# Softmax weights in ten transposed blocks, normalisation halves joined on GpSimd, and a new order of work in a decoder layer

### Which function is being tuned?

```python
def _layernorm(x, axis=-1, eps=1e-05):
    m = jnp.mean(x, axis=axis, keepdims=True)
    v = jnp.var(x, axis=axis, keepdims=True)
    return (x - m) / jnp.sqrt(v + eps)
...
        attn = jnp.einsum('bhqd,bhkd->bhqk', q, k) * scale
        attn = jnp.clip(attn, -CLAMP, CLAMP)
        attn = jax.nn.softmax(attn, axis=-1)
        attn = jnp.where(jnp.any(jnp.isnan(attn)), jnp.asarray(1.0 / Nkv, attn.dtype), attn)
        x = jnp.einsum('bhqk,bhkd->bqhd', attn, v).reshape(B, Nq, Cq)
        return x @ Wo + bo
...
    x = x + _L0_attn_ref(_layernorm(x, axis=-1), ...)
    x = x + _L0_xattn_ref(_layernorm(x, axis=-1), ctx_768, ...)
    x = x + _L0_ffn_ref(_layernorm(x, axis=-1), ...)
```

### What does the change do?

- The keys of a tile are split in 64 and 13. The weights lie in `z` as 16 heads x 64 keys, then 16 heads x 13 keys, so ten blocks cover them: eight of two heads x 64 keys (128 columns) and two of eight heads x 13 keys (104 columns). They take three turns in the `PT` banks per tile instead of four.
- The values come in the same two forms: `values2_A` projects 64 keys twice (for an even and an odd head), `values2_B` projects 13 keys eight times, masked by head. The context is loaded with those keys repeated, in six transfers per group instead of one.
- A head's scores start every 128 columns of `S` instead of every 77. The subtraction of the maximum is two instructions.
- `bn_stats` leaves count, mean and scaled variance of the even and of the odd elements. VectorE's `bn_aggr` that joined them is gone; `inverse_root` on GpSimd joins them for four tiles at once.
- Every engine's `body` has another order of steps, with other lags between groups, and `USES` another order of turns.

```diff
+KA = 64
+KB = NK - KA
+CG = 2 * KA + 8 * KB
...
 def load_ctx(g):
-                sp.dma_start(cg[:, g % 2, :], ctxT[:, g * c:(g + 1) * c]).then_inc(ctx_in[g % 2], 16)
+                sp.dma_start(dst[:, :, KA:KA + NK], src).then_inc(ctx_in[g % 2], 16)
+                sp.dma_start(dst[:, :, 0:KA], src[:, :, 0:KA]).then_inc(ctx_in[g % 2], 16)
+                for b in range(T):
+                    sp.dma_start(dst[:, b, KA + NK:CG].rearrange("c (n k) -> c n k", k=KB),
+                                 bc(src[:, b, KA:NK], 1, 7)).then_inc(ctx_in[g % 2], 16)
...
 def weights_T(g, b, c):   # TensorE
-                for h in range(HG):
-                    at = (c * HG + h) * NK
-                    ins = pe.transpose(PT[c % 2][0:NK, h * P:(h + 1) * P], z[:, b % 2, at:at + NK], ident[:])
+                if c == 1:
+                    for pair in range(2):
+                        ins = pe.transpose(PT[turn % 2][0:8 * KB, pair * P:(pair + 1) * P],
+                                           z[:, b % 2, NH * KA + pair * 8 * KB:NH * KA + (pair + 1) * 8 * KB], ident[:])
+                else:
+                    for m in range(4):
+                        at = (2 * c + m) * P
+                        ins = pe.transpose(PT[turn % 2][:, m * P:(m + 1) * P], z[:, b % 2, at:at + P], ident[:])
...
 def by_values(g, b, pair):
-                for j in range(HG):
+                for piece in range(3):
                     for half in range(2):
...
 def values2_B(g):   # ScalarE
+                for o in range(2):
+                    for j in range(HG):
+                        h = HG * o + j
+                        ins = act.activation(into[:, :, o, 2, j * HD:(j + 1) * HD], got[:, :, o, j, :], ACT.Copy,
+                                             scale=maskB[:, h:h + 1])
...
 def inverse_root(...):   # GpSimd
-                pool.tensor_scalar(shift[:], mv[:, :, 0], -1.0, None, ALU.mult)
-                pool.tensor_scalar(dst[:], mv[:, :, 1], eps, None, ALU.add).then_inc(part, 1)
-                pool.wait_ge(part, g + 1)
-                pool.tensor_tensor(dst[:], dst[:], expo[:, 0:T], ALU.pow).then_inc(ready, 1)
+                pool.tensor_tensor(both, even_odd[:, :, 0, 1:3], even_odd[:, :, 1, 1:3], ALU.add)
+                pool.tensor_tensor(apart, even_odd[:, :, 0, 1], even_odd[:, :, 1, 1], ALU.subtract)\
+                    .then_inc(part, 1)
+                pool.wait_ge(part, 4 * g + 1)
+                pool.tensor_scalar(spread, both[:, :, 1], 4.0 / P, 4.0 * eps, ALU.mult, ALU.add)
+                pool.tensor_tensor(apart2, apart, apart, ALU.mult).then_inc(part, 1)
+                pool.wait_ge(part, 4 * g + 2)
+                pool.tensor_tensor(spread, spread, apart2, ALU.add).then_inc(part, 1)
+                pool.wait_ge(part, 4 * g + 3)
+                pool.tensor_tensor(root, spread, expo[:, 0:T], ALU.pow).then_inc(part, 1)
+                pool.wait_ge(part, 4 * g + 4)
+                pool.tensor_tensor(dst[:], bc(root, 2, 2), two_less[:], ALU.mult).then_inc(ready, 1)
                 pool.wait_ge(ready, 2 * g + 1)
-                pool.tensor_tensor(shift[:], shift[:], dst[:], ALU.mult).then_inc(ready, 1)
+                pool.tensor_tensor(shift[:], both[:, :, 0], dst[:, :, 1], ALU.mult).then_inc(ready, 1)
...
 def halves_of(src, st, sem_stats, used, g):   # VectorE
                 for b in range(T):
                     dve.bn_stats(st[:, b, :], src(b)).then_inc(sem_stats, 1)
-                for b in range(T):
-                    wait_apart(dve, sem_stats, g * T + b + 1)
-                    dve.bn_aggr(mv[:, b, :], st[:, b, :]).then_inc(sem_moments, 1)
...
 def shifted(g, b):
+                for keys, at in ((slice(0, KA), 0), (slice(KA, NK), NH * KA)):
+                    n_keys = keys.stop - keys.start
+                    ins = dve.scalar_tensor_tensor(
+                        out=z[:, b % 2, at:at + NH * n_keys].rearrange("p (h k) -> p h k", k=n_keys),
+                        in0=heads[:, :, keys], scalar=-CLAMP, in1=bc(mclip[:], 2, n_keys),
+                        op0=ALU.max, op1=ALU.subtract)
```

More of the change, by code:

```diff
@@ L80, in use_of @@
     at = [n for n, _ in USES].index(name)
-    bank, i = at % 2, g + USES[at][1]
-    before = sum(1 for n, lag in USES[bank::2] for j in range(i) if live(n, j - lag))
-    return bank, before + sum(1 for n, lag in USES[bank:at:2] if live(n, i - lag))
+    bank, i = at % BANKS, g + USES[at][1]
+    before = sum(1 for n, lag in USES[bank::BANKS] for j in range(i) if live(n, j - lag))
+    return bank, before + sum(1 for n, lag in USES[bank:at:BANKS] if live(n, i - lag))
 def decoder_layer(nc, x, ctxT, wA, wC, wr, w1, w2, vrow, vcol, out, expert_rows, y_rows):
@@ L144, in decoder_layer @@
         hst = sb("hst", [P, T, 6])
-        hmv = sb("hmv", [P, T, 2])
-        hrs = sb("hrs", [P, T])
+        hrs = sb("hrs", [P, T, 2])
+        part_sums, hpart_sums, part_sums2, part_sums3 = (sb(f"part_sums_{name}", [P, T, 6]) for name in ("1", "h", "2", "3"))
+        two_less = sb("two_less", [P, T, 2])
         hshift = sb("hshift", [P, T])
@@ L236, in decoder_layer @@
         cleared, lists_ready = sem("cleared"), sem("lists_ready")
-        filled = [sem(f"filled{m}") for m in range(2)]
-        freed = [sem(f"freed{m}") for m in range(2)]
-        stats, moments, rs_part, rs_ready = sem("stats"), sem("moments"), sem("rs_part"), sem("rs_ready")
+        filled = [sem(f"filled{m}") for m in range(BANKS)]
+        freed = [sem(f"freed{m}") for m in range(BANKS)]
+        stats, rs_part, rs_ready = sem("stats"), sem("rs_part"), sem("rs_ready")
         xn_ready, xb_ready, xbeta_ready = sem("xn_ready"), sem("xb_ready"), sem("xbeta_ready")
@@ L673, in by_values @@
                 n = g * T + b
-                pe.wait_ge(pt_freed, n * 4 + 2 * pair + 2)
+                pe.wait_ge(pt_freed, n * 3 + 2 + pair)
                 if pair == 0:
-                    after(pe, freed, "v2", g)
+                    after(pe, freed, "vA", g)
+                    after(pe, freed, "vB", g)
                     pv, done = begin(f"pv{b}", g)
@@ L680, in by_values @@
                     pv, done = bank[m], filled[m]
-                for j in range(HG):
+                for piece in range(3):
                     for half in range(2):
-                        h = (2 * pair + half) * HG + j
-                        ins = pe.matmul(pv[64 * half:64 * half + 64, pair * P:(pair + 1) * P], v2[:, b, h, :],
-                                        pT[:, b % 2, h * P:(h + 1) * P], start=(j == 0), stop=(j == HG - 1))
+                        q = 2 * pair + half
+                        rows = 8 * KB if piece == 2 else P
+                        at = (4 + pair) * P if piece == 2 else (6 * pair + 2 * half + piece) * P
+                        ins = pe.matmul(pv[64 * half:64 * half + 64, pair * P:(pair + 1) * P],
+                                        v2[0:rows, b, 3 * q + piece, :], pT[0:rows, b % 2, at:at + P],
+                                        start=(piece == 0), stop=(piece == 2))
                 if pair == 1:
@@ L726, in body @@
             def body(i):
+                g = i - 7
+                if 0 <= g < NG:
+                    by_values(g, 3, 0)
+                    by_values(g, 3, 1)
+                g = i - 6
+                if 0 <= g < NG:
+                    values2_A(g)
+                g = i - 7
+                if 0 <= g < NG:
+                    output_T(g, 3)
+                g = i - 6
+                if 0 <= g < NG:
+                    weights_T(g, 1, 0)
+                    weights_T(g, 1, 1)
                 g = i - 5
@@ L728, in body @@
                 if 0 <= g < NG:
-                    weights_T(g, 2, 3)
-                    weights_T(g, 3, 0)
+                    keys2(g)
+                g = i - 6
+                if 0 <= g < NG:
+                    values2_B(g)
+                    scores(g, 3)
+                g = i - 7
+                if 0 <= g < NG:
+                    heads_T(g)
+                g = i - 6
+                if 0 <= g < NG:
+                    weights_T(g, 1, 2)
+                g = i - 4
+                if 0 <= g < NG:
+                    state(g, 0)
@@ new lines, in body @@
+                g = i - 7
+                if 0 <= g < NG:
+                    heads_out(g)
+                g = i - 4
+                if 0 <= g < NG:
+                    numerators(g, 0)
+                g = i - 6
+                if 0 <= g < NG:
+                    weights_T(g, 2, 0)
+                    by_values(g, 0, 0)
+                    by_values(g, 0, 1)
+                g = i - 5
+                if 0 <= g < NG:
+                    x2n_T(g)
+                g = i - 6
+                if 0 <= g < NG:
+                    weights_T(g, 2, 1)
@@ new lines, in body @@
+                g = i - 4
+                if 0 <= g < NG:
+                    state(g, 1)
+                g = i - 5
+                if 0 <= g < NG:
+                    queries2(g)
```

(232 more changed lines are left out.)

325 lines of the change are left out of this document (81 added, 244 removed), and 3 rows, old and new, of the table USES.

### What does the profiler show before the change?

How to read it: one execution, slowest core, us unless ns; L and a number is a source line. 1 busy time by engine, 2 the same in 40 slices (tenths; PEclk the granted TensorE clock), 3 DMA queues, 4 the chain that set the end, 5 groups by cost and what they waited for, 6 DMA issues and landing times.

```text
span 977.5 us, 25634 instructions
## 1 busy us (share of the span) xinstructions
PE 835.5 (85%) x7507; PEld 720.7 (74%) x7507; DVE 667.5 (68%) x1795; ACT 622.0 (64%) x1181; POOL 568.1 (58%) x740
## 2 busy tenths in 40 slices
PE   2679999997999998998968789518999999999960
PEld 1457878785788776876857667418999999999960
DVE  1588988989988898899858568333545555555543
ACT  2478888884888886887856466314666666666630
POOL 6464445554487777677677656763555455554540
PEclk9899999998999999999979689758999999999985
DMA  9900000000000000000001001332222223333339
GB/s 276 384 7 6 3 6 7 7 2 6 7 24 28 23 12 23 26 12 21 31 21 44 7 24 40 117 86 59 69 66 68 68 58 84 100 100 99 98 90 304
DMA packets 70847, 61.40 MB, mean 63 GB/s; under 512 B 9051, under 2 KB 64065, under 8 KB 70496
## 3 DMA queue, kind: packets, MB, share of 16 engines
q1 hardware_dynamic: 51760, 37.34, 13.1%
q0 software_dynamic: 8704, 17.00, 5.3%
q10 hardware_dynamic: 10288, 5.89, 2.1%
HBM read 29.48 MB, written 31.75 MB: 63 GB/s over the span
## 4 chain that ended last, share of the span: by engine, by line
PE 69%; DVE 13%; issue 7%; POOL 4%; ACT 4%; DMA 4%; SPq 0%; ACTq 0%; POOLq 0%; DVEq 0%
PE S L405 14%; PE PT L416 13%; PE bank L684 10%; PE PT L668 9%; PE bank L578 8%; PE bank L584 3%; PE S L655 3%; DVE S L1381 3%; POOL expert_rows L1227 2%; DVE z L1392 2%; PE bank L396 2%; PE bank L633 1%; PE bank L644 1%; PE bank L694 1%; PE bank L600 1%
## 5 line engine op out<-in xcount | busy, mean ns | idle before, releaser
L471 POOL DMA_INDIRECT y_rows<-x_hg,xt x144 | 142.7, 991 | 148.0 <-DVE x_hg L430 126.1
L987 ACT COPY w_s<-PT 77x512 f32<-77x512 f32 x256 | 144.0, 581 | 57.6 <-PE PT L668 56.0
L405 PE MATMUL S<-xtT,hs_hn 128*128 128x128 f32 x1152 | 157.9, 281 | 0.3
L668 PE MATMUL PT<-ident,z 128*77 128x128 f32 x1024 | 154.2, 285 | 3.0 <-ACT z L979 1.5
L1227 POOL DMA_INDIRECT expert_rows<-row,slot x128 | 131.8, 1030 | 40.8 <-issue 39.0
L416 PE MATMUL PT<-xb_xbeta,z 128*128 128x128 f32 x1152 | 152.6, 276 | 0.0
L405 PEld LDWEIGHTS S<-xtT,hs_hn 128*128 128x128 f32 x1152 | 141.3, 193 | 4.2 <-issue 1.2
L416 PEld LDWEIGHTS PT<-xb_xbeta,z 128*128 128x128 f32 x1152 | 140.8, 193 | 0.0
L668 PEld LDWEIGHTS PT<-ident,z 128*77 128x77 f32 x1024 | 122.1, 153 | 24.2 <-issue 19.8
L457 ACT COPY xb_xbeta<-w_s 128x512 f32 x144 | 89.2, 619 | 78.5 <-PE PT L416 63.4
L684 PE MATMUL bank<-w_s,v 77*64 77x128 f32 x2048 | 129.4, 280 | 0.0
(11 more groups left out here) (178 smaller groups left out, 1422.7 us busy)
## 6 DMA issues: line engine op xcount, KB each, us to landing
xt<-expert_rows SPq DMA_DIRECT2D x144, 65.5 KB, 1.8
y_rows<-zeros SPq DMA_DIRECT2D x16, 512.0 KB, 6.4
xs<-x SPq DMA_DIRECT2D x16, 256.0 KB, 4.0
w_s<-w SPq DMA_DIRECT2D x2, 2048.0 KB, 10.2
qT_cT<-y_rows SPq DMA_DIRECT2D x16, 256.0 KB
w_s<-y_rows SPq DMA_DIRECT2D x16, 256.0 KB, 4.6
out<-w_s ACTq DMA_DIRECT2D x16, 256.0 KB, 5.0
y_rows<-x_hg,xt POOLq DMA_INDIRECT x144
```

The costliest lines, as they stand in the source:

```text
L405: ins = pe.matmul(S[:, slot % 4, c * BLK:(c + 1) * BLK], w1_e[:, slot % 2, c * P:(c + 1) * P], xtT[:, slot % 2, :], start=True, stop=True)
L471: pool.indirect_dma_start(out=y_rows[kt], out_offset=bass.IndirectOffsetOnAxis(ap=xt[:, slot, P:P + 1].bitcast(U32), axis=0), in_=ys[:, sl ...
L668: ins = pe.transpose(PT[c % 2][0:NK, h * P:(h + 1) * P], z[:, b % 2, at:at + NK], ident[:])
L987: act.copy(pT[:, b % 2, c * 512:(c + 1) * 512], PT[c % 2][0:NK, :]).then_inc(pt_freed, 1)
```

### What were the times without the change?

| | before |
|---|---|
| time, median of 3 | 976.08 us (975.97 to 977.68) |
| profiled execution | 979.29 us, span 977.5 us |
| TensorE matmul busy | 835.5 us (85%) |
| VectorE busy | 667.5 us (68%) |
| ScalarE busy | 622.0 us (64%) |
| GpSimd busy | 568.1 us (58%) |

### Faster or slower?

Change in run time: +5.3%.

The changed kernel takes 1029.65 us against 976.88 us before, a ratio of 1.0526 (95% interval 1.0505 to 1.0548). The ratio goes by the fast executions alone: one of the changed kernel's four took 2208.55 us, and the other three 1028.24 to 1030.15 us. The forecast was 934 us. The profiled execution took 1029.15 us with a span of 1027.4 us.

A forecast was written before the change was run, and what follows sets the result against it. The prediction took TensorE to bound the attention stage, at 32.53 us per group of four tiles. Saving 2.9 us per group, 47 us over sixteen, and adding 5 at the start gave 976 - 47 + 5 = 934 us, range 912 to 960.

The forecast's parts named there:

- the way to the other side: Attention stage: GpSimd becomes what all wait for, the period grows to 33 us, giving 989 us; chance of slower 0.06.
- Nearly all of the chain is TensorE, so 3.6 us less TensorE makes a group 2.9 us shorter: Attention groups: TensorE falls from 30.9 to 27.3 us; the group of four tiles from 32.53 to 29.6 us.
- GpSimd's added work lies off the path: Attention normalisations: four short operations each add 4 us per group, to about 29 us where GpSimd scatters, off the path.
- VectorE loses 2.5 us per group: Attention groups: sixteen aggregations of 154 ns go, the split subtraction adds about 0.4 us; VectorE falls to 26.6 us.
- The new order was taken to cost nothing: Order of steps in the attention stage: no term in the sum; named only with GpSimd's 33 us period.
- The start: Before the first group: context loads of 52-byte pieces and more GpSimd set-up add some 5 us.

### Why was the prediction wrong?

The prediction gave 934 us, faster; the kernel took 1029.65 us against 976.88 us. It did name, as the way to the other side, a period set by GpSimd with a time of 989 us, and gave it 6 chances in 100. A group with scatters did come out at 33.8 us, with GpSimd in the way, but the time is 41 us above those 989, as most of the loss lies in other stretches.

**The main cause.** Of the three parts of the change, two are each enough to make the kernel with ten blocks slow: the new order of work, and the join of the normalisation halves on GpSimd. The ten blocks alone took 970.4 us. With the join on GpSimd added, in the old order, 1017.3 us. With the new order added and the aggregation left on VectorE, 1025.4 us. With both, 1029.65 us. So undoing only the join in the changed kernel gains 4 us and undoing only the order 12 us, while undoing both gains 59. Where the time goes is told by the starts of `kk`, the instruction of VectorE that every one of the 16 groups has once. In us, from the profiled executions:

| | to group 1 | 1 to 4 (fill) | 4 to 7 | 7 to 13 | 13 to 16 | rest |
|---|---|---|---|---|---|---|
| before | 24.1 | 63.9 | 97.3 | 211.6 | 113.2 | 467.4 |
| ten blocks alone | 25.9 | 63.7 | 95.0 | 211.0 | 112.7 | 462.3 |
| ten blocks and join | 26.8 | 69.3 | 101.9 | 231.5 | 122.7 | 463.8 |
| ten blocks and new order | 29.4 | 81.7 | 102.6 | 216.7 | 132.9 | 461.9 |
| all three | 29.3 | 83.2 | 96.9 | 219.5 | 133.3 | 465.1 |

In the changed kernel the loss lies mainly in the fill and in the last three intervals, 19 and 20 us, and it is nearly the same there with the join undone. So in the kernel as it was changed the new order is the main cause. The join is a second cause that would have been enough by itself: in the old order it costs 47 us, most of it in groups 7 to 13, and in the new one it adds 4.

**"Nearly all of the chain is TensorE, so 3.6 us less TensorE makes a group 2.9 us shorter": wrong.** In a stretch without scatters the kernel before had TensorE 99% busy, but VectorE 89% (stretch, its length, then busy us of TensorE, its weight loads, VectorE, ScalarE and GpSimd over two groups):

```profile
121.00:186.00 65.00, 64.25 (x632) 51.97 (x630) 57.96 (x143) 55.17 (x111) 34.39 (x51) 1.00 0.02 6
```

With the ten blocks alone TensorE's busy time per group fell by 2.3 us (32.1 to 29.8; 3.6 had been forecast), and the group by 0.9 us, from 32.5 to 31.65. In the stretch with scatters it fell from 32.5 to 32.4 us, with TensorE at 91% and VectorE at 90% and many short waits between them. The next limit lay right behind the full engine. That alone takes the forecast from 934 to about 970 us. (The 30.9 us of TensorE per group that the prediction started from was the mean of a stretch with a group of 39.4 us in it, so TensorE looked less full than it was.)

**"GpSimd's added work lies off the path": wrong.** Its added work was sized well: over two groups without scatters GpSimd was busy 41.4 us instead of 34.4, so 3.5 us more per group where 4 had been forecast. But a join is a chain of dependent steps with a wait after each, 2.75 us from the first step to the end, and everything behind it in GpSimd's list, which is in fixed order, waits too. With join and ten blocks in the old order the chain of waits lay on GpSimd for 12.6 us without a break, through three joins and two sums, in a cycle of 35.8 us per group. GpSimd, the last of the five busy times below, was only 56% busy there (39.8 of 71.5 us over two groups):

```profile
162.20:233.70 71.50, 62.50 (x533) 46.53 (x533) 55.43 (x118) 52.03 (x115) 39.83 (x83) 0.95 0.09 12
```

In the changed kernel the stretch with scatters is a chain almost wholly on GpSimd, 33.8 us per group with GpSimd 85% busy; against the 32.5 us of before that is little, as the new order's costs lie elsewhere.

**"VectorE loses 2.5 us per group": the aggregations went, the time did not.** In the changed kernel VectorE is busy 29.0 us per group without scatters, as in the kernel before (29.0). The subtraction in two parts took 12.0 us for eight tiles instead of 11.5, and the clamp behind it (an instruction in place on `z`) 9.8 us instead of 6.9. The clamp's median is 0.80 us in both kernels, yet in that stretch it took 1.23 us on average and 0.87 before:

```profile
L1402 DVE TENSOR_SCALAR z<-z 128x1232 f32<-128x1232 f32 x8 | 6.9, 866 | 0.2
L1479 DVE TENSOR_SCALAR z<-z 128x1232 f32<-128x1232 f32 x8 | 9.8, 1228 | 0.1
```

With the join undone in the changed kernel it was 0.97 us, so most of the added time goes with GpSimd's added work.

**The new order was taken to cost nothing.** It has no term in the prediction's sum and appears only in its way to the other side. With ten blocks and the aggregation on VectorE it took the kernel from 970.4 to 1025.4 us. Of these 55 us, 3.5 lie before the first keys, 18 in the fill, 7.6 in groups 4 to 7 (34.7 us for a steady one instead of 31.65), 5.7 in groups 7 to 13 and 20 in the last three intervals; the plain groups with scatters are no longer than in the old order (32.3 and 32.4 us). In the changed kernel, whose first groups start 21.5, 31.0 and 30.7 us apart where they were 15.3, 20.4 and 28.2, the chain of waits shows the reason for the first of these intervals:

```profile
44.00 1.02 POOL part_sums_h L1245
...
48.67 1.27 POOL x_hg L1273
...
50.37 0.47 DVE st L1380 x2
50.84 0.60 DVE kk L1409
```

The new list of VectorE puts the statistics of `x1` for one group ahead of the keys of the next (`kk`), so the second group waits for nearly the whole first attention of the first, GpSimd's join included; in the old list those statistics came after. TensorE's granted clock, as a share of full speed, was 0.66 and 0.65 in the first two of these intervals and 1.00 and 0.83 before; with the join undone it was 0.97 and 0.74, and the fill only 1.5 us shorter, so the lower clock is not what makes it long. Which of the order's many moves costs the rest was not isolated: taking away seven of the eight masked copies, which the chain of waits had shown on the path, gave 0.3 us of 32.3, as TensorE's own list was as long beside them. The cause of the 20 us in the last three intervals is open too. In the changed kernel TensorE's scores start late twice there while waiting for nothing that the profile shows, 18.4 us together (13.8 with the join undone); in the kernel before one such pause of 10.2 us stands on ScalarE.

**The start** came out in size, by luck: 5 us were forecast for context pieces and GpSimd's set-up, and 5.2 us measured up to the first keys. But the ten blocks with their context pieces brought 1.8 us of it, and with the join 2.8; the rest came with the new order.

### What carries over to other kernels?

A full engine does not promise that its savings shorten the loop: take the busy time of the next engine, here 89%, as the bound on what can be had, and expect waits before even that is reached. Work moved to an engine that is half idle is on the path if its result is waited for; count the length of its dependent chain and of all that stands behind it in that engine's list, not its busy time. A new order of work has to be priced by itself, fill and last groups included. Each part of a bundled change has to be run alone, as two parts can each hide what the other costs: here undoing one gained 4 or 12 us, and undoing both 59.

### What did the hardware show that was not expected?

VectorE and GpSimd hold each other up. The same `kk` instruction (two inputs from SBUF, 128x512) took 0.69 us at best and 1.77 us at worst in the kernel before, and the clamp in place from 0.77 to 2.55 us. GpSimd's sum `x_hg` took from 1.26 to 1.59 us there and up to 1.72 in the changed kernel. Two places in the kernel before (start, length, both in us):

```profile
185.23 1.27 POOL L1189 TENSOR_TENSOR x_hg<-x_hg,xb_xbeta 128x512 f32<-128x512 f32 x1
185.30 1.75 DVE L1332 SCALAR_TENSOR_TENSOR kk<-ek,rk 128x512 f32<-128x512 f32 x1
...
292.46 0.69 DVE L1332 SCALAR_TENSOR_TENSOR kk<-ek,rk 128x512 f32<-128x512 f32 x1
292.78 0.44 POOL L1165 TENSOR_TENSOR shift<-shift,rs 128x4 f32<-128x4 f32 x1
```

In the first, GpSimd's sum starts 0.07 us before `kk`; `kk` takes 1.06 us longer and ends 0.55 us after the sum. In the second, `kk` runs first and takes 0.69 us, and GpSimd's small product, which starts meanwhile, takes 0.44 us instead of 0.20. The added time of `kk` is about 1.05 us in nine of the 16 groups of the kernel before.

The Trainium skill, "SBUF — State Buffer", section "Who interferes with whom", says that the two engines share a pair of ports, which is an exclusive lock, and that a VectorE instruction with two inputs in SBUF contends with a GpSimd instruction that reads SBUF. The trace agrees so far as the one that starts second is held up by roughly what is left of the other, 1.06 us for `kk` behind the sum of 1.27 us; no run here took the sharing away by itself.
